# The softmax sums of two neighbouring key blocks, added on GpSimd and multiplied once

### Which function is being tuned?

```python
x = L0(x, ...)                                   # adapter with a chosen expert, layer norm; x is (2, 2048, 512)
h = layernorm(x, gamma1, beta1)
Q, K, V = heads(h @ Wq + bq), heads(h @ Wk + bk), heads(h @ Wv + bv)     # 16 heads of 32
scores = jnp.einsum('bhqd,bhkd->bhqk', Q, K) / np.sqrt(D_HEAD)
scores = jnp.where(causal, scores, -jnp.inf)
attn = jax.nn.softmax(scores, axis=-1)
ctx = jnp.einsum('bhqk,bhkd->bhqd', attn, V)
x1 = x + ctx @ Wo + bo
x2 = x1 + gelu(layernorm(x1, gamma2, beta2) @ W1 + b1) @ W2 + b2
out = x + g * (x2 - x)
```

### What was edited?

In the first eight steps of groups 0 to 2, GpSimd adds the `probs` of an even step and of the odd one after it, head by head, into a new tile `pair`; the 32 columns that only the even step has are copied. TensorE multiplies `pair` with ones once, in the odd step's turn, over the even step's width. ScalarE does not overwrite a `probs` tile before its pair is added, TensorE's wait for the turned sums of the group before moves to the step of the first sum, GpSimd begins a pair only after TensorE's sums of the pair before (there is one `pair` tile), and the divisions on GpSimd are placed between the additions, after the second pair of a group.

```diff
+    def in_pair(n):
+        b, k = steps[n]
+        return blocks[b][2] - blocks[b][1] == OWN and k < len(range(0, OWN, OWN_ROWS)) // 2
+    closing = [n for n in range(len(steps)) if in_pair(n) and steps[n][1] % 2]
+    pair_number = {n: i for i, n in enumerate(closing)}
     TAIL = 6
     OPENING = 2
     share, at = {n: [] for n in range(len(steps))}, OPENING
...
         qs = sh.qs + [sb("q_stack2", [P, HG, OWN], F32R)]
         ks = sh.ks
         probs = [sb(f"probs{i}", [P, HG, OWN]) for i in range(PROBS)]
+        pair = sb("pair", [P, HG, OWN])
         ident, ones, mask, causal, ident_h = sh.ident, sh.ones, sh.mask, sh.causal, sh.ident_h
         junk = sb("junk_b", [P, RING, CHUNK], BF16)
         mpart = sb("mpart", [P, 2, QT, HG, QT])
...
         m_stacked = [sem(f"m_stacked{i}") for i in range(2)]
         s_done = sem("s_done")
         exp_done = sem("exp_done")
+        gap_copied = sem("gap_copied")
+        pair_added = sem("pair_added")
         pv_done = sem("pv_done")
         o_taken = sem("o_taken")
         sum_turned = sem("sum_turned")
...
                 pool.tensor_tensor(cts[1][:, g, columns(b)], cx[:, columns(b)], cts[0][:, g, columns(b)].bitcast(F32),
                                    ALU.subtract).then_inc(ct_split, 1)
-            for b in range(NB - 1):
-                divide(b)
+            def add_pair(n):
+                first, second = probs[(n - 1) % PROBS], probs[n % PROBS]
+                i, end = pair_number[n], blocks[steps[n][0]][2]
+                pool.wait_ge(exp_done, HG * n)
+                if i:
+                    pool.wait_ge(pv_done, closing[i - 1] + 1)
+                pool.tensor_copy(pair[:, :, offset(n - 1):offset(n)], first[:, :, offset(n - 1):offset(n)])\
+                    .then_inc(gap_copied, 1)
+                for h in range(HG):
+                    pool.wait_ge(exp_done, HG * n + h + 1)
+                    pool.tensor_tensor(pair[:, h, offset(n):end], first[:, h, offset(n):end], second[:, h, offset(n):end],
+                                       ALU.add).then_inc(pair_added, 1)
+            for n, (b, k) in enumerate(steps):
+                if n in pair_number:
+                    add_pair(n)
+                if b and k == LAG + 2:
+                    divide(b - 1)
             divide(NB - 1)
         @block.scalar
...
                 if n >= PROBS:
                     act.wait_ge(pv_done, n - PROBS + 1)
+                    if in_pair(n - PROBS):
+                        act.wait_ge(pair_added, HG * (pair_number[n - PROBS + (n % 2 == 0)] + 1))
                 for h in range(HG):
                     act.wait_ge(s_done, HG * n + h + 1)
                     nc.scalar.activation(probs[n % PROBS][:, h, off:end], ps_s[(HG * n + h) % SCORE_BANKS][:, off:end],
...
                 if k == 0 and b:
                     pe.wait_ge(o_taken, b)
+                if b and k == (1 if in_pair(n) else 0):
                     pe.wait_ge(sum_turned, b)
                 last = n == last_step[b]
                 for h in range(HG):
...
                                    probs[n % PROBS][:, h, off:end], start=(k == 0), stop=last)
                 if between:
                     unit(between[0])
-                for h in range(HG):
-                    mm = pe.matmul(ps_sum[h * DH:(h + 1) * DH, off:end], ones[:, :], probs[n % PROBS][:, h, off:end],
-                                   start=(k == 0), stop=last)
+                if n in pair_number:
+                    pe.wait_ge(gap_copied, pair_number[n] + 1)
+                    pe.wait_ge(pair_added, HG * (pair_number[n] + 1))
+                    off = offset(n - 1)
+                    for h in range(HG):
+                        mm = pe.matmul(ps_sum[h * DH:(h + 1) * DH, off:end], ones[:, :], pair[:, h, off:end],
+                                       start=(k == 1), stop=last)
+                elif not in_pair(n):
+                    for h in range(HG):
+                        mm = pe.matmul(ps_sum[h * DH:(h + 1) * DH, off:end], ones[:, :], probs[n % PROBS][:, h, off:end],
+                                       start=(k == 0), stop=last)
                 mm.then_inc(pv_done, 1)
             for _ in range(6):
```

### Where does the old version spend its time?

How to read it: one execution, slowest core, us unless ns; L and a number is a source line. 1 busy time by engine, 2 the same in 40 slices (tenths; PEclk the granted TensorE clock), 3 DMA queues, 4 the chain that set the end, 5 groups by cost and what they waited for, 6 DMA issues and landing times. The chain is left out here.

```text
span 523.7 us, 7714 instructions; the slowest of 8 cores (514.2 to 523.7 us)
## 1 busy us (share of the span) xinstructions
PE 459.3 (88%) x2965; PEld 322.2 (62%) x2965; DVE 280.5 (54%) x587; ACT 199.2 (38%) x457; POOL 142.2 (27%) x112
## 2 busy tenths in 40 slices
PE   0484798998988999899999999999996749999996
PEld 0342477686667888644564564576765538888885
DVE  2639186385493079676586646446111765743343
ACT  2222613335114661144463347456531553333310
POOL 1061661704514321000002002002013564637400
PEclk9956898998999999999999999999955959999999
DMA  7933046073073499452247256000002353423002
GB/s 196 319 116 100 1 116 224 2 219 123 3 215 84 109 262 269 123 108 61 63 90 173 61 123 141 2 3 3 3 1 67 143 155 82 107 55 81 1 0 80
DMA packets 33607, 53.48 MB, mean 102 GB/s; under 512 B 3088, under 2 KB 10384, under 8 KB 33568
## 3 DMA queue, kind: packets, MB, share of 16 engines
q1 hardware_dynamic: 33504, 52.91, 37.6%
q0 software_dynamic: 32, 0.07, 0.0%
q10 hardware_dynamic: 34, 0.02, 0.0%
HBM read 40.27 MB, written 12.58 MB: 101 GB/s over the span
## 5 line engine op out<-in xcount | busy, mean ns | idle before, releaser
L1226 ACT ACTIVATE probs<-ps_s 128x256 f32<-128x256 f32 (+15 forms) x288 | 83.9, 379 | 107.4 <-PE ps_s L1362 104.0
L1353 PE MATMUL ps_s<-q_stack,k_stack 98*128 98x256 f32 (+15 forms) x288 | 67.6, 327 | 0.6 <-ACT probs L1226 0.5
L1353 PEld LDWEIGHTS ps_s<-q_stack,k_stack 98*128 98x128 f32 x288 | 49.3, 199 | 29.7 <-ACT probs L1226 24.9
L1257 DVE TENSOR_REDUCE mpart<-ps_m 128x1 f32<-128x512 f32 x72 | 47.9, 688 | 29.8 <-PE ps_m L109 29.7
L1548 POOL TENSOR_TENSOR w_lo<-w_stage,w_hi 128x512 fp32r<-128x512 f32 x32 | 47.6, 1516 | 34.4 <-ACT w_hi L1563 34.4
L1201 POOL TENSOR_TENSOR cx<-o_sb,rec_b 128x512 f32<-128x512 f32 (+1 forms) x5 | 5.3, 1057 | 185.4 <-DVE rec_b L1297 185.4
L109 PE MATMUL ps_m<-k_stack,q_stack 96*128 96x512 f32 x120 | 52.9, 444 | 2.3 <-DVE mpart L1257 1.4
L1376 PE MATMUL ps_o<-probs,v_all 128*32 128x256 f32 (+15 forms) x576 | 46.4, 396 | 0.4 <-issue 0.2
L1260 DVE CUSTOM_DVE_ANT_0 junk_b<-ps_m,mask_keys 128x512 bf16<-128x512 f32 x48 | 32.5, 690 | 24.9 <-PE ps_m L109 24.2
L1381 PE MATMUL ps_sum<-probs,ones 128*32 128x256 f32 (+15 forms) x576 | 45.2, 388 | 0.0
L109 PEld LDWEIGHTS ps_m<-k_stack,q_stack 96*128 96x128 f32 x120 | 22.5, 188 | 23.9 <-DVE mpart L1257 14.1
(11 more groups left out here) (210 smaller groups left out, 923.7 us busy)
## 6 DMA issues: line engine op xcount, KB each, us to landing
k_stack<-k_scratch SPq DMA_DIRECT2D x48, 256.0 KB, 5.0
k_scratch<-qk_out SPq DMA_DIRECT2D x16, 512.0 KB, 7.4
w_stage<-in_w SPq DMA_DIRECT2D x32, 256.0 KB, 3.3
xtf<-in_xt SPq DMA_DIRECT2D x4, 1024.0 KB, 8.2
xn<-in_x SPq DMA_DIRECT2D x4, 1024.0 KB, 10.5
q_stack<-q_scratch SPq DMA_DIRECT2D x12, 256.0 KB, 6.6
q_scratch<-qk_out SPq DMA_DIRECT2D x4, 512.0 KB, 9.7
nrm<-in_wk SPq DMA_DIRECT2D x1, 1024.0 KB, 13.4
```

What stands on the lines that cost most here:

```text
L1226: nc.scalar.activation(probs[n % PROBS][:, h, off:end], ps_s[(HG * n + h) % SCORE_BANKS][:, off:end], ACT.Exp, scale=SCALE).then_inc(exp_d ...
L1257: nc.vector.tensor_reduce(out, ps[:, :], AX.X, ALU.max).then_inc(unit_free, 1)
L1353: mm = pe.matmul(ps[:, off:end], ks[g % 2][0:MROWS, k // CT, h, k % CT * P:(k % CT + 1) * P], qs[g % 3][0:MROWS, h, off:end], start=True, ...
```

### How long did it take before?

| what | value |
|---|---|
| time, median of 3 (lowest, highest) | 524.68 us (522.89, 525.08) |
| profiled execution: its time, span of its slowest core | 525.47 us, 523.7 us |
| spans of the 8 cores | 514.2 to 523.7 us |
| busy: TensorE, VectorE, ScalarE, GpSimd | 88%, 54%, 38%, 27% |
| 221 to 258 us (first steps of group 0): TensorE, VectorE, ScalarE, GpSimd busy | 36.03, 25.79, 16.85, 0.00 us of 37 |
| 271 to 307 us (first steps of group 1): the same | 35.08, 22.71, 16.35, 3.17 us of 36 |
| granted TensorE clock in both stretches | 1.00 |
| all sums, line 1381: busy, in 576 instructions | 45.2 us |

### What happened to the run time?

Faster: a run takes 0.66% less time than it did.

| | before | after |
|---|---|---|
| median of 20 runs each | 525.4 us | 522.3 us |
| ratio of the times, 95% interval | | 0.9934 (0.9916 to 0.9951) |
| profiled execution: time, span of its slowest core | 525.47, 523.7 us | 521.84, 519.9 us |
| GpSimd busy | 142.2 us | 192.2 us |
| granted clock, 260 to 290 us, core by core | 1.00 on all eight | 0.89 on seven, 0.94 on one |

The kernel became 0.66% faster, 3.4 us, where 8.0 us were forecast; 522.3 us lies above the range of 513.3 to 521.5.

What follows compares the result with a forecast made beforehand. TensorE was taken as the bound in the attention stage, busy 36.03 of 37 us in group 0's first steps. 10.2 less 1.4 less 0.8 gave 8.0 us: 524.7 to 516.7 us, range 513.3 to 521.5.

Steps and rivals of the forecast that it cites:

- 10.2 us of sums removed from TensorE: Attention stage, three groups: the odd steps' sums of 480, 416, 352 and 288 columns go, saving 10.2 us on TensorE.
- 1.4 for the division on GpSimd: Groups 1 and 2: the division, about 3.2 us, stands between the second and third pairs; 1.4 us taken off the gain.
- 0.8 for VectorE: VectorE turns the previous group's sums while TensorE waits for a unit's bank, so fewer sums gain nothing there; 0.8 us off.
- the added work costs only GpSimd's own time: Additions lie on nearly idle GpSimd: 3.2 to 4.8 us a pair, and 0.4 us for the copy.
- 18.5 us from the first pair's sums to the fourth's: Groups 1 and 2: estimated TensorE time over that stretch; GpSimd's and TensorE's turns in between come to as much.
- 5.2 us, in the narrowest case: Between one pair's sums and the next closing sums: 5.2 us, 4.5 without the sum between, enough for GpSimd's 3.6 us.
- The way in which it might have become slower: GpSimd's additions lose time to other engines; at one and a half times 1.285 us, about 532 us; slower given 0.09.
- 0.8 to 1.2 had been estimated: GpSimd's addition time per head, estimated by width from 1.285 us for 512 columns: 0.8 to 1.2 us.

### Why was the prediction wrong?

The forecast was a gain of 8.0 us: 10.2 us of sums removed from TensorE, less 1.4 for the division on GpSimd, less 0.8 for VectorE. Measured were 3.4 us. The direction was right, the size was not: one step failed, that the added work costs only GpSimd's own time, and one term was too large, the 10.2 us. A step is the work on one block of 128 keys, a group is four heads, and a pair is an even step and the odd one after it. Times of groups below are of their first eight steps, from the start of the first product with the values to that of the ninth.

**The main cause: GpSimd's additions fall on a VectorE copy at the start of group 1.** The forecast took the added work to cost only GpSimd's own time, and its only price for VectorE had nothing to do with GpSimd. But at the start of group 1 VectorE spreads the reciprocals of group 0's softmax sums with a copy, and that copy took 1.50 us instead of 0.43 while GpSimd added. VectorE, late by 1.07 us, was later to free the PSUM bank into which TensorE multiplies its next unit (for the maxima of the next group); TensorE waited 2.1 us for it instead of 0.9, and then ran for some microseconds with a granted clock of about 0.50, on all eight cores at this place, on none before. The first two steps of group 1 took 11.4 to 12.9 us, after 9.5 before the change; with the additions held back until the copy had ended they took 8.8 us on six cores of eight, at the full clock. So the collision, with the fall of the clock that followed it, cost 2.6 us on the best core, up to 4.0 on others. It does not come from the missing sums: in the kernel before, with the additions run beside it and unused, the copy also took 1.50 us, and the two steps went from 9.52 to 10.59 us even where the clock stayed. The Trainium skill, "SBUF — State Buffer", section "SBUF: two separate sides", says that GpSimd shares a pair of ports with certain VectorE instructions, those in a two-port mode or with two SBUF inputs, and that whichever starts first holds the pair to its end while the other is blocked; the trace fits this for the copy, which began together with an addition and ended 0.3 us after it, while the next addition took 1.38 us instead of 1.20; in group 2 it began 0.6 us into an addition and ended 0.3 us after that one. In which mode the copy ran, and in group 1, where the two starts lie 0.02 us apart, which had the ports first, the trace does not show.

**The sums on TensorE: the term was too large.** The 10.2 us were busy times of the rows of four widths. With all additions left out, and so no work of GpSimd in the way, the three groups gained 2.2, 2.6 and 2.5 us, 7.3 together, where 9.4 were forecast after VectorE's 0.8. In group 0 the reason is shown: TensorE's waits for VectorE's banks rose from 0.2 to 1.5 us, since a step without sums sends two units one after the other. I had foreseen such a loss only for the steps in which VectorE turns the sums, at the start of groups 1 and 2, and there it did not show: in group 1 the wait for the bank was 0.9 us before and 1.0 without additions. For the shortfall in groups 1 and 2 (0.8 and 0.9 us of the rows' 3.4 each) a reason can only be argued: in the trace before, where sums of group 2 follow the products with the values directly, they begin 0.83 us after these, which last 1.01, so that part of the row's time overlaps. The Trainium skill, "Trainium Kernel Development and Optimization", section "Performance Expectations", calls matmul busy time a bad metric for how near a kernel is to its limit, because matmuls are pipelined; here 10.2 us of busy rows were worth 7.3 us of steps, which is in line with that only for the overlap argued above, as in group 0 the reason was waiting.

**The division: the term was about right, the place was not.** 1.4 us were taken off for groups 1 and 2 together, because the division of the group before, about 3.2 us of GpSimd, stands between the second and the third pair. There was no wait for a pair in group 1, whose steps are longer; in group 2 TensorE waited 1.5 us for the third pair. With the division moved behind the fourth pair that wait was gone and the eight steps of group 2 fell from 23.0 to 21.6 us. The forecast had used one length for both groups, 18.5 us from the first pair's sums to the fourth's; without additions it was 18.5 us in group 1 and 15.6 in group 2. So that 1.4 came close to 1.5 was in part luck. The forecast also gave GpSimd 5.2 us, in the narrowest case, between the sums of one odd step and those of the next. That distance is of group 0; in group 2 of the same trace, the one before the change, it is 4.1 us (336.65 to 340.76):

```profile
335.87 0.78 PE L1381 MATMUL ps_sum<-probs,ones 128*32 128x352 f32 x8
...
340.76 0.67 PE L1381 MATMUL ps_sum<-probs,ones 128*32 128x288 f32 x8
```

Against the kernel without additions, 20.8, group 2 lost 2.2 us in all. Of the rest about 0.4 us is the spreading copy, which took 0.87 us there too (the first two steps took 6.7 us, and 6.3 without additions), and about 0.3 is the third pair, which comes only just in time even with the division moved.

**The way in which it might have become slower did not happen.** It was feared that the additions would take one and a half times as long. They took 1.24, 1.08, 0.94 and 0.80 us by width on average, where 0.8 to 1.2 had been estimated. The contention was there, but it was VectorE that paid.

On the best core the steps of the three groups fell from 80.7 to 78.2 us: 7.3 us of TensorE, less 2.6 for the collision, less 2.2 in group 2, are these 2.5. On the other seven the steps gained between nothing and 1.3 us. That the time fell by 3.4 us has to do with the metric, the slowest core: the clock also falls at the start of group 2 and at the end of the stage, on four cores of the trace before and on others after. In the two profiled executions the attention stage of the slowest core, from its first product with the values to its last, took 168.9 us before and 167.6 after; most of the 3.8 us by which the span fell lies ahead of that (227.1 and 224.7 us), where the change hardly acts and the cores of the trace before differ by 4.5 us among themselves. How much of the 3.4 us the change itself gave was not settled. With both moves made, the additions held back until the copy had ended and the division behind the fourth pair, the kernel took 0.9883 of the time before (0.9817 to 0.9948), about 6 us less: near the 8.0 us that had been looked for, less the 2.1 us by which TensorE's term was too large.

### What carries over to other kernels?

Before work goes to an idle GpSimd, list what VectorE does at the same moments: here a copy inside SBUF that fell on a GpSimd addition waited it out, and as TensorE waits on that chain, the one microsecond cost 1.1 us where the clock stayed and 2.6 to 4.0 in the changed kernel, where it fell. Move such work by one wait, behind the copy, and keep other work (here a division) from between links of a chain of hand-overs. Size a removed group of matmuls by the distance of starts with and without it, not by its busy time, and ask what its time was covering: here the reductions of VectorE.

### What did the runs show of the hardware?

- GpSimd's additions did not slow all of VectorE: beside them a transpose of 512 columns took 0.71 us as before, and reductions out of PSUM kept 0.69 us. Only the copy from SBUF to SBUF that spreads the reciprocals grew, from 0.43 to 1.50 us in group 1 and to 0.87 in group 2 on most cores; in both cases it ended after the end of an addition that ran when it began or began with it.
- A wait of TensorE of about 2 us was followed by a fall of the clock, to about 0.50, on all eight cores of the changed kernel at one place, on all eight with only the division moved, and on seven of eight of the kernel before with additions beside it; waits of 0.9 to 1.0 us at the same place left it at 1.00 on eight of eight cores before, and on six or seven of eight in the three changed kernels in which the copy took 0.43 us. So the longer wait went with the fall nearly always, but neither wait settles it alone. On the core of the kernel before with additions that waited 2.0 us and kept the clock, the copy's delay cost its 1.07 us and no more; on its other cores the two steps took up to 3.0 us longer than on this one.
